# Cross-attention in a four-sublayer kernel: six fp32 products become three fp16 passes each, and a row transfer changes its issuing queue

## The diff under test

Fp16 parts in the second attention, and another queue for the rows of maxima.

Each operand of the six products is scaled by a power of two and held as a high and a low fp16 part; each product is the sum of high·high, high·low and low·high. The powers come from the largest magnitudes of the four weights (read on DVE in the first dense iteration) and of the context (one DVE reduction a sequence in head attention). After each product ACT writes the high part and DVE now writes the low part, so that all banks are freed by DVE. The context is staged in fp32 and split in each iteration, the weights once. The making of ternary chunks is spread over more jobs. The transfer of the rows of maxima is issued by GpSimd instead of ACT.

```diff
...
                     wait(act, maxrow[g + 2], 16 * b)
                 nc.scalar.activation(nrow[g % 2][:], pM[0:3 * G, :], ACT.Copy).then_inc(s["nm_act"], 1)
-                act.wait_ge(s["nm_act"], 4 * b + g + 1)
-                act.dma_start(Qs[MAX_ROW:MAX_ROW + 3, g, :, :], nrow[g % 2][:]).then_inc(maxrow[g], 16)
...
@@ -1016,6 +1015,12 @@
                                                 msrc[:, c:c + 1], 1.0, ALU.mult, ALU.mult)
                     x.then_inc(s["vt_ready"] if c == DK - 1 else s["vcopy"], 1)
+            def max_rows(b, g):
+                pool.wait_ge(s["nm_act"], 4 * b + g + 1)
+                wait(pool, s["b_pe"], 64 * b + 16 * g - 48)
+                pool.dma_start(Qs[MAX_ROW:MAX_ROW + 3, g, :, :], nrow[g % 2][:]).then_inc(maxrow[g], 16)
...
             def body(b, first, last, ending):
                 for g in range(NG):
                     if not last and g < 2:
                         split(b + 1, g, (0,))
+                    if g < NG - 1:
+                        max_rows(b, g + 1)
+                    elif not last:
+                        max_rows(b + 1, 0)
...
+            def context_peak(b):
+                dve.wait_ge(s["cx_in"], 16 * (b + 1))
+                nc.vector.tensor_reduce(ctx_top[:, b:b + 1], cx[:].rearrange("p k d -> p (k d)"), AX.X, ALU.max,
+                                        apply_absolute_value=True).then_inc(s["cx_topped"], 1)
...
@@ -1248,6 +1265,8 @@
                                 v_evac(b + 1, half)
                         if g == 1 and c == 3 and not ending:
                             ln_stats(b + 2)
+                        if g == 2 and c == 1 and not last:
+                            context_peak(b + 1)
...
-        wat = {n: sb("w1" + n, [P, DK, D], F32) for n in ("q", "k", "v", "o")}
+        wat = {n: sb("w1" + n, [P, 2, DK, D], FP16) for n in ("q", "k", "v", "o")}
...
         wf = [hid1[:, i].rearrange("p f t -> p (f t)").bitcast(F32) for i in range(2)]
-        qt = sb("qt", [P, DK, S], F32)
-        kt = sb("kt", [P, DK, S], F32)
-        v = [sb(f"v{h}", [P, SK, D], F32) for h in range(2)]
-        cn = [sb(f"cn{h}", [P, SK, D], F32) for h in range(2)]
-        ct = [sb(f"ct{h}", [P, DK, S], F32) for h in range(2)]
-        pr = [sb(f"pr{h}", [P, SK, D], F32) for h in range(2)]
-        pT = sb("pT", [P, DK, S], F32)
-        oT = sb("oT", [P, DK, S], F32)
+        att = sb("att", [P, 8, DK * S], F32)
+        parts = [att[:, i].bitcast(FP16).rearrange("p (r k n) -> p r k n", r=2, n=S) for i in range(4)]
+        qt, kt, pT, oT = parts
+        v = [att[:, 4 + h].bitcast(FP16).rearrange("p (r k d) -> p r k d", r=2, d=D) for h in range(2)]
+        pr = [att[:, 6 + h].rearrange("p (k d) -> p k d", d=D) for h in range(2)]
+        cn = [sb(f"cn{h}", [P, 2, SK, D], FP16) for h in range(2)]
+        ct = [sb(f"ct{h}", [P, 2, DK, S], FP16) for h in range(2)]
+        WAT = ("k", "v", "q", "o")
+        raw = {n: att[:, 2 * i:2 * i + 2].rearrange("p a n -> p (a n)") for i, n in enumerate(WAT)}
...
@@ -1341,13 +1387,13 @@
         N = len(JOBS)
         assert N % 4 == 0
         ACTS = {"up", "q", "k", "v", "s", "pt", "av", "turn"}
-        DVES = {"up", "s", "down", "wo"}
+        DVES = ACTS | {"down", "wo"}
         def acts(job):
             return job[0] in ACTS
         def dves(job):
-            return job[0] in DVES or (job[0] == "turn" and job[1] != 1)
+            return job[0] in DVES
...
@@ -1392,7 +1438,18 @@
         CHUNKS = 12
         SUM_AFTER = [3, 4, 5, 6, 8, 9, 10, 11, 12, 13, 14, 16]
-        MAKE_BEFORE = {("s", 1, 0, 0): (0, 2), ("s", 1, 1, 0): (2, 10), ("wo", 1, 0, 0): (10, 12)}
+        MAKE_BEFORE = {("s", 1, 0, 0): (0, 2), ("k", 1, 1, 0): (2, 3), ("q", 1, 1, 0): (3, 4), ("pt", 1, 0, 0): (4, 5),
+                       ("v", 1, 1, 0): (5, 6), ("s", 1, 1, 0): (6, 7), ("av", 1, 0, 0): (7, 9), ("av", 1, 1, 0): (9, 11),
+                       ("turn", 2, 0, 0): (11, 12)}
+        TOP_AFTER = {0: "k", 1: "v", 2: "q", 3: "o"}
+        SPLIT_AFTER = {9: "k", 10: "q", 11: "v", 12: "o"}
+        CONTEXT_AFTER = [14, 15, 18, 20]
...
+        def by(kind):
+            if kind in "kv":
+                return kv_scale[:, "kv".index(kind):"kv".index(kind) + 1]
+            return {"q": 1.0 / (XS * D), "pt": 2.0 ** 15, "av": 1.0 / (2.0 ** 15 * D)}[kind]
...
-            for n in ("q", "k", "v", "o"):
-                sp.dma_start(wat[n][:], A[f"a1w{n}t"].rearrange("(k p) e -> p k e", p=P)).then_inc(w_in, 16)
+            for n in WAT:
+                sp.dma_start(raw[n].rearrange("p (k e) -> p k e", e=D),
+                             A[f"a1w{n}t"].rearrange("(k p) e -> p k e", p=P)).then_inc(raw_in[n], 16)
...
@@ -1443,6 +1510,8 @@
             def ternary_chunks():
                 for n in range(CHUNKS):
                     load_chunk(n, False)
+                load_context(0, 2)
+                load_context(0, 3)
...
-            def contexts(it, h):
-                sp.dma_start(cn[h][:], c_src[2 * it + h]).then_inc(c_in[h], 16)
-                sp.dma_start(ct[h][:], ct_src[2 * it + h]).then_inc(c_in[h], 16)
+            def load_context(it, i):
+                wait(sp, ctx_low, 4 * it + i - 1)
+                src = (ct_src, c_src)[i // 2][2 * it + i % 2]
+                sp.dma_start(stage[i % 2][:].rearrange("p (k n) -> p k n", n=src.shape[-1]), src).then_inc(stage_in[i % 2], 16)
             def body(it, last=False):
-                for h in range(2):
-                    wait(sp, made, made_at(it, find("av", 1, h)) - N)
-                    contexts(it, h)
+                load_context(it, 0)
+                load_context(it, 1)
                 if isinstance(it, int) and it == 0:
                     ternary_chunks()
+                else:
+                    load_context(it, 2)
...
             def free(it, n):
                 m = n - 4
                 if m >= 0:
-                    sem_, val = (dve_did, dve_at(it, m)) if turned_by(m) == "dve" else (act_did, act_at(it, m))
+                    sem_, val = dve_did, dve_at(it, m)
                 else:
-                    m += N
-                    sem_, val = (dve_did, dve_at(it, m) - D_PER) if turned_by(m) == "dve" else (act_did, act_at(it, m) - A_PER)
+                    sem_, val = dve_did, dve_at(it, m + N) - D_PER
                 if isinstance(val, int) and val <= 0:
                     return
                 pe.wait_ge(sem_, val)
...
+                first = isinstance(it, int) and it == 0 and h == 0
                 if kind in "qk":
                     if kind == "k":
-                        pe.wait_ge(act_did, turn_count("act", it, 1, h))
-                        if isinstance(it, int) and it == 0 and h == 0:
-                            pe.wait_ge(w_in, 64)
+                        wait(pe, dve_did, turn_count("dve", it, 1, h))
+                    if first:
+                        pe.wait_ge(w_low, {"k": 1, "q": 2}[kind])
                     for e in range(DK):
                         for k in range(DK):
-                            y = nc.tensor.matmul(ps_[:, e // 2, (e % 2) * S:(e % 2 + 1) * S],
-                                                 wat[kind][:, k, P * e:P * (e + 1)], xt[:, k, :],
-                                                 start=(k == 0), stop=(k == DK - 1))
+                            for r, part in ((0, xh), (0, xl), (1, xh)):
+                                y = nc.tensor.matmul(ps_[:, e // 2, (e % 2) * S:(e % 2 + 1) * S],
+                                                     wat[kind][:, r, k, P * e:P * (e + 1)], part[:, k, :],
+                                                     start=(k == 0 and r == 0 and part is xh), stop=(k == DK - 1 and r == 1))
                     return y
                 if kind == "v":
+                    if first:
+                        pe.wait_ge(w_low, 3)
                     for t in range(SK):
                         for k in range(DK):
-                            y = nc.tensor.matmul(ps_[:, t, :], xt[:, k, P * t:P * (t + 1)], wat["v"][:, k, :],
-                                                 start=(k == 0), stop=(k == DK - 1))
+                            for r, part in ((0, xh), (1, xh), (0, xl)):
+                                y = nc.tensor.matmul(ps_[:, t, :], part[:, k, P * t:P * (t + 1)], wat["v"][:, r, k, :],
+                                                     start=(k == 0 and r == 0 and part is xh), stop=(k == DK - 1 and part is xl))
                     return y
                 if kind == "s":
-                    pe.wait_ge(act_did, act_at(it, find("q", 1, h)))
-                    pe.wait_ge(c_in[h], 32 * (it + 1))
+                    pe.wait_ge(dve_did, dve_at(it, find("k", 1, h)))
+                    pe.wait_ge(ctx_low, 4 * it + h + 1)
+                    pe.wait_ge(dve_did, dve_at(it, find("q", 1, h)))
                     for t in range(SK):
                         for n, keys in enumerate((ct[h], kt)):
```

(182 more changed lines are left out.)

12 lines of the change are left out of this document (8 added, 4 removed).

## The computation

```python
x = x + L0_xattn(layernorm(x), ctx_2048, mask, mask, Wq, bq, Wk, bk, Wv, bv)   # 16 heads
x = x + L0_ffn(layernorm(x), weight1, weight2, weight3)                         # NF4 weights, silu gate
x = x + L1_xattn(layernorm(x), mask2, ctx_2048, ctx_2048, wq, wk, wv, wo)       # the part changed
x = x + L1_ffn(layernorm(x), w1, w2, w3)                                        # ternary weights

def L1_xattn(x, mask, k_cache, v_cache, wq, wk, wv, wo):
    q = einsum('bsd,ed->bse', x, wq)
    k = concatenate([k_cache, einsum('bsd,ed->bse', x, wk)], axis=1)
    v = concatenate([v_cache, einsum('bsd,ed->bse', x, wv)], axis=1)
    attn = softmax(einsum('bqd,bkd->bqk', q, k) / sqrt(512), axis=-1)
    return einsum('bqd,ed->bqe', einsum('bqk,bkd->bqd', attn, v), wo)
```

## Baseline

| | before |
|---|---|
| time, median of 3 (lowest to highest) | 1588.51 us (1588.39 to 1589.93) |
| the profiled execution: its own time, its span | 1587.9 us, 1586.1 us |
| PE / PEld busy | 1477.4 us (93%) / 863.7 us (54%) |
| DVE / ACT / POOL busy | 919.3 (58%) / 570.4 (36%) / 255.1 us (16%) |
| mean granted TensorE clock | 0.981 of full speed |
| chain that ended last | PE 68%, DVE 14%, DMA 7%, ACT 5%, ACT's queue 1% |

### Its profile

How to read it: one execution, slowest core, us unless ns; L and a number is a source line. 1 busy time by engine, 2 the same in 40 slices (tenths; PEclk the granted TensorE clock), 3 DMA queues, 4 the chain that set the end, 5 groups by cost and what they waited for, 6 DMA issues and landing times.

```text
span 1586.1 us, 21810 instructions
## 1 busy us (share of the span) xinstructions
PE 1477.4 (93%) x8366; PEld 863.7 (54%) x8366; DVE 919.3 (58%) x1724; ACT 570.4 (36%) x905; POOL 255.1 (16%) x463
## 2 busy tenths in 40 slices
PE   4899899999998999988999998999989999999998
PEld 1344333333333333325677776787767767767776
DVE  9887777778777777864646446303455014571053
ACT  4567266566655566662511111111111211111110
POOL 5023062342624335100000000000000000000000
PEclk9899799999999999999999999999999999999999
DMA  5012223243433333214634011000020000200000
GB/s 169 5 31 84 69 76 108 95 132 96 129 113 122 114 109 111 82 42 177 214 100 126 1 59 49 1 0 1 28 81 1 0 0 28 80 1 1 0 1 27
DMA packets 65917, 105.56 MB, mean 67 GB/s; under 512 B 12527, under 2 KB 37623, under 8 KB 65799
## 3 DMA queue, kind: packets, MB, share of 16 engines
q1 hardware_dynamic: 65335, 103.77, 20.5%
q10 hardware_dynamic: 480, 0.39, 0.1%
HBM read 82.40 MB, written 21.35 MB: 65 GB/s over the span
## 4 chain that ended last, share of the span: by engine, by line
PE 68%; DVE 14%; DMA 7%; ACT 5%; issue 2%; SPq 2%; ACTq 1%; POOL 0%; DVEq 0%; POOLq 0%
PE double L1519 11%; PE double L1533 9%; PE double L1543 7%; PE pV L845 6%; PE level L364 4%; PE level L826 4%; PE double L1582 4%; PE double L1575 3%; PE double L1559 3%; PE double L1550 3%; PE level L835 3%; DMA xres<-in_x 3%; PE pM L780 3%; DVE nmx L1146 3%; PE pM L786 2%
## 5 line engine op out<-in xcount | busy, mean ns | idle before, releaser
L1146 DVE TENSOR_REDUCE nmx<-level 128x1 f32<-128x512 f32 x512 | 322.1, 682 | 62.9 <-PE level L826 62.2
L921 ACT ACTIVATE prob<-level 128x512 f32<-128x512 f32 x512 | 269.4, 602 | 138.5 <-PE level L835 137.3
L835 PE MATMUL level<-Qs,Ks 108*128 108x512 bf16 x512 | 194.7, 383 | 22.1 <-ACT prob L921 21.9
L826 PE MATMUL level<-Ks,Qs 105*128 105x512 bf16 x512 | 201.2, 395 | 8.1 <-DVE nmx L1146 6.1
L1620 ACT ACTIVATE th<-double 128x512 f32<-128x512 f32 x96 | 53.9, 561 | 405.6 <-PE double L1519 209.6
L1519 PE MATMUL double<-x_parts,f0w 128*128 128x256 f16 x1408 | 157.1, 274 | 4.3 <-PEq L501 1.6
L1519 PE MATMUL double<-x_parts,f1w 128*128 128x256 f16 x1408 | 155.2, 273 | 0.0
L364 PE MATMUL level<-prob,x_parts 128*128 128x512 bf16 x540 | 122.5, 384 | 32.8 <-ACT prob L316 14.7
L1519 PEld LDWEIGHTS double<-x_parts,f0w 128*128 128x128 bf16 x1408 | 138.1, 98 | 24.0 <-DVE hid L1717 2.3
L1519 PEld LDWEIGHTS double<-x_parts,f1w 128*128 128x128 bf16 x1408 | 137.7, 98 | 19.2 <-issue 2.3
L1663 POOL TENSOR_TENSOR rstd<-meanvar,halfpow 128x2 f32<-128x2 f32 x22 | 15.2, 689 | 777.9 <-DVE meanvar L1683 777.9
(11 more groups left out here) (174 smaller groups left out, 1878.5 us busy)
## 6 DMA issues: line engine op xcount, KB each, us to landing
scr_q<-qp SPq DMA_DIRECT2D x16, 384.0 KB, 9.1
scr_k<-qp SPq DMA_DIRECT2D x16, 384.0 KB, 3.4
Qs<-scr_q SPq DMA_DIRECT2D x32, 192.0 KB
Ks<-scr_k SPq DMA_DIRECT2D x32, 192.0 KB
hid<-in_f1w1t SPq DMA_DIRECT2D x8, 704.0 KB, 6.2
hid<-in_f1w2t SPq DMA_DIRECT2D x8, 704.0 KB, 4.1
xin<-in_x SPq DMA_DIRECT2D x8, 512.0 KB, 13.1
cx<-in_ctx SPq DMA_DIRECT2D x8, 512.0 KB, 13.3
```

The source lines that it names most:

```text
L826: nc.tensor.matmul(pA[n % 3], Qs[0:MAX_ROW, g, j, P * tt:P * (tt + 1)], Ks[0:MAX_ROW, g, j, :], start=True, stop=True).then_inc(s["a_pe"], 1)
L835: nc.tensor.matmul(pB[n % 3], Ks[:, g, j, P * c:P * (c + 1)], Qs[:, g, j, :], start=True, stop=True).then_inc(s["b_pe"], 1)
L921: nc.scalar.activation(prob[:, c, j, :], pB[(64 * b + 16 * g + 4 * c + j) % 3], ACT.Exp).then_inc(s["exp_done"], 1)
L1146: nc.vector.tensor_reduce(nmx[:, g % 2, u // 4, u % 4:u % 4 + 1], pA[(64 * b + 16 * g + u) % 3], AX.X, ALU.max, negate=True).then_inc(s["m ...
```

## On the chip

The kernel now needs 3.9% less time.

The changed kernel takes 1529.34 us (median of 4, 1524.93 to 1531.47) against 1589.22 us before (median of 4 on the same chip): a ratio of 0.9608, with a 95% interval of 0.9593 to 0.9623, 60 us less. On another chip the same pair gave 0.9621 (0.9601 to 0.9641). The profiled execution took 1524.93 us, the fastest of the four, so the trace shows 63 us less than before (span 1586.1 to 1523.1 us).

The account below looks back on a forecast made before the run. The prediction took PE to bound the dense block, with almost no idle time there. Its terms, -98 + 8 + 12 - 4 = -82 us, gave 1507 us, between 1487 and 1530.

Parts of the forecast that it names:

- fewer passes on PE: Dense block's six products: fp16 passes take 31.8 us a half instead of 44.1, removing 98 us over eight halves.
- shorter cover in the dense block: Ahead of the second feed-forward layer: shorter products hide less of the norm, about 2 us an iteration, 8 in all.
- a crowded first iteration: First dense iteration: DVE, also making ternary chunks, becomes nearly full as weights are bounded and split; 12 us lost.
- head attention: Stage ahead of the dense block: issues leaving ACT gain perhaps 9 us, context reductions give back about 5; net -4.
- the issues that leave ACT: Head attention: 32 issues of 0.73 us leave ACT, 23 us, of which perhaps 9 were on the path.
- the context's reductions: Head attention: eight reductions on busy DVE, about 1.2 us each, give back about 5 us.
- The forecast's rival: Dense block: 48 products each wait about 2.3 us for ACT and DVE passes; about 1613 us, chance of slower 0.04.

## Looking back

### Why the direction and the range held and the gain was smaller than forecast

The forecast was 82 us less, in four terms: fewer passes on PE -98, shorter cover in the dense block +8, a crowded first iteration +12, head attention -4. The kernel became 60 us faster (63 in the two profiles compared here). That the time lay inside the range was partly luck: 1529.34 us is 0.7 us from its upper end of 1530, two of the four executions were above that end, and the median on the other chip was 1530.21 us. The passes gave 18 us less than forecast, and the first iteration took 9 us more, its share of the cover counted; the later iterations took 1 us less, head attention gave 3 us more, and 4 us came from the spread named below.

**Main cause of the gain: three fp16 passes instead of an fp32 product.** A product takes 5.24 us instead of 6.91, and 48 products save 48 x 1.67 = 80 us at most. With a fourth fp16 pass put in, and nothing else changed, the attention stretch of a later iteration rose from 67.4 to 87.85 us, beside 87.24 with fp32, and the kernel took 1601.6 us in one execution. So here an fp32 product costs what four fp16 passes cost. The Trainium skill's page "FP8 and Floating Point Precision", section "TensorE Precision Notes", states that true fp32 is four passes of high and low parts; the trace agrees in time, with 87.24 beside 87.85 us.

**The term that was mis-sized: the passes removed 80 us and not 98.** The prediction added up busy times of groups to 44.1 us a half iteration of fp32 products. From start to start the six products take 6 x 6.91 = 41.5 us. Those busy times overstate them mostly because the score and value products alternate between two operands: each short stretch of one group is counted to the end of its last matmul, which overlaps the next stretch (in the values' product 1.03 us are counted where the next stretch starts after 0.86). The values' two groups stood at 24.6 us each for six products, 8.2 us a product, where 6.91 is the pace. The three-pass side was nearly right, 31.8 us forecast against 6 x 5.24 = 31.4.

**The cover in later iterations was enough.** The prediction feared 2 us an iteration ahead of the second feed-forward layer. In the second iteration of the changed kernel PE waits 0.66 us there, and the attention stretch keeps 19.8 of 20.0 us. DVE is busy 29.9 us of that stretch's 67.4, up from 12.4 of 87, and hides all its low parts. Iterations 2 to 4 gave back 4.6 us in all, 4.0 of them in the feed-forward stretches; those differ by up to 2.4 us between iterations of the kernel with the row transfer alone too, and what sets that was not tried.

**The first iteration cost 23 us, not 12 (14 with its share of the cover).** It became 3.3 us longer than before: 5.7 us more ahead of the first k product, and only 2.4 of attention's 20 us saved. The forecast named the mechanism rightly, a DVE that is nearly full; its size was an estimate, and half of what was measured. In attention, DVE has 31.6 us of ternary work and all the low parts, 62.2 us of 85 in all, in one order, and the order has waits in it. DVE's timeline after, from the point where it turns to the sum for the thresholds:
```profile
811.38 0.15 DVE L1909 TENSOR_REDUCE abs_row<-abs_sum 128x3 f32<-128x12 f32 x1
818.80 0.67 DVE L1911 TENSOR_REDUCE abs_total<-abs_all 128x3 f32<-128x384 f32 x1 [7.26 <-DMA abs_all<-scr_peak]
...
823.21 0.95 DVE L1919 TENSOR_SCALAR f1w<-hid,neg_threshold 128x1408 bf16<-128x1408 f32 x1
824.20 1.68 DVE L1920 SCALAR_TENSOR_TENSOR f1w<-hid,threshold,f1w 128x1408 bf16<-128x1408 f32 x1
825.80 1.22 DVE L1843 TENSOR_REDUCE mx<-double 128x2 f32<-128x1024 f32 x1
```

The scores that `mx` reads were done by about 813 us, and the transposes that need what ACT makes of them waited until 829:
```profile
811.31 1.47 PE L1631 MATMUL double<-att 128*128 128x256 f16 x12
...
829.15 1.94 PE L1639 MATMUL double<-identf,att 128*128 128x128 f32 x8 [5.89 <-ACT att L1714]
```

Before, the same sum took as long (7.46 us), but PE was slower and DVE waited for the scores:
```profile
813.16 0.67 DVE L1752 TENSOR_REDUCE abs_total<-abs_all 128x3 f32<-128x384 f32 x1 [7.46 <-DMA abs_all<-scr_peak]
...
824.60 1.22 DVE L1736 TENSOR_REDUCE mx<-double 128x2 f32<-128x1024 f32 x1 [4.35 <-PE double L1559]
```

What PE waited for after, around the first iteration:
```profile
PE double L1639 <- ACT att L1714: 8.4, 2, 5.9
PE double L1685 <- DVE tops L1865: 3.7, 1, 3.7
PE double L1584 <- DVE x_parts L1809: 2.7, 1, 2.7
PE double L1663 <- DVE att L1847: 2.2, 2, 1.7
PE double L1598 <- DVE hid L1824: 1.8, 1, 1.8
...
PE double L1584 <- DVE bound L1875: 1.4, 1, 1.4
```

The amount of DVE work is the larger part. With the ternary chunks made in 64 of their 1408 columns only, the attention stretch fell from 85.0 to 72.8 us, 12.2 of the 17.6 us that it lies above the 67.4 of later iterations, and the kernel took about 16 us less. With the sum and the first chunks moved behind the maxima, nothing was gained (0.9645 of before against 0.9608): the 5.9 us wait went, and one of 12.8 us came at the next scores. The 5.7 us ahead of attention lie beside PE's waits for the weights' largest magnitudes (3.7 us) and for the scales (1.4 us) and a late hidden part (1.8 us), 6.9 us against 2.1 us of waits there before; that was read from the trace and not tried alone. In a second profile of the changed kernel, on another chip, the same waits stand there, and the first feed-forward layer is 2.8 us longer at a lower granted clock (last section), so in that one the first iteration cost 26 us.

**Head attention gave 7 us, where 4 were forecast, and both of its parts were larger than forecast.** The prediction set 9 us for the issues that leave ACT and 5 us back for the context's reductions. The row transfer alone, put into the kernel before, made it 16.4 us faster (interval 12.7 to 19.9) and head attention 13.0 us shorter in the trace: PE's wait for ACT fell from 21.4 us, in 32 waits beside 32 issues, to 0.8 us. An issue of 0.73 us on a busy ACT seems to hold up an exponential that PE waits for, so most of the 23 us of issues counted. The rest of the change gave back 6 of the 13.0 us. The reductions are 3 to 4 of them: with them narrowed to 64 of 1024 columns the kernel took 4.1 us less and head attention 3.1 us less, and PE's wait on DVE's row maxima fell from 19.5 to 14.9 us. What the remainder is was not tried; PE's wait for DVE's sum with the residual, behind the load of x, grew as well, from 5.6 us before to 8.5 with the row transfer alone and 11.7 in the changed kernel. The dense block starts 10.8 us earlier in the two profiles, but 3.6 of these arose while the quantised weights were made, and are mostly spread between executions: the first copy of the maxima came at 185.9 us in this profile of the changed kernel, at 187.1 in its second, and at 189.5 before. "Trainium Kernel Development and Optimization" in the Trainium skill, section "Key Constraints", states that issuing transfers from several engines saves only the sequencer's issue time; the row transfer's gain of 16.4 us agrees with that, being under the 32 x 0.73 = 23 us that ACT spent on issues.

The sum of the two profiles: -80 for the passes, +23 for the first iteration, +5 for the later ones, -7 for head attention and -4 ahead of it, mostly spread, are -63 us, the difference of the spans. The forecast's rival, a DVE queue that makes each product wait for its splits (1613 us), holds in the first iteration alone, and for a few products there.

### What to carry to other kernels

Take a product's cost from the starts of successive products, not from a group's busy time over its count, above all where groups alternate. When a change makes one engine's jobs shorter, look for the stretch where another engine's in-order queue already holds one-time work: that stretch saves little, whatever the steady ones save. A small transfer issued from an engine that feeds the bottleneck can cost most of its issue time each time; count it against that engine's waits. Measure a stage from its own first instruction: here a third of the dense block's earlier start came from the stage ahead of it, whose time varies between executions.

### What the runs showed of the hardware that was not expected

After a wait PE's granted clock fell. Around the 5.9 us wait of the changed kernel (window, us; busy time of PE, PEld, DVE, ACT, POOL; clock, DMA share, GB/s):
```profile
823.00:829.00 6.00, 0.26 (x3) 0.00 (x0) 4.21 (x5) 1.62 (x5) 0.00 (x0) 0.85 0.68 228
829.00:831.00 2.00, 1.85 (x9) 1.82 (x10) 0.92 (x1) 2.00 (x4) 0.00 (x0) 0.50 0.13 45
831.00:838.00 7.00, 6.79 (x25) 2.55 (x23) 6.93 (x7) 2.05 (x4) 0.00 (x0) 0.78 0.32 103
838.00:845.00 7.00, 6.00 (x55) 5.40 (x56) 6.93 (x6) 0.94 (x1) 0.00 (x0) 1.00 0.59 206
```

When PE resumed, the granted clock was 0.50 of full speed, the 1.2 GHz level, and it was full again from 838 us on. The v product of that stretch took 6.91 us instead of 5.34, and the eight transposes 1.94 instead of 1.04: 2.5 us on top of the wait itself.

Not every wait does this, and the same wait can differ between executions. The stretch with PE's 3.7 us wait for the weights' largest magnitudes, up to the second feed-forward product, in the first profile of the changed kernel and in its second:
```profile
742.48:757.45 14.97, 11.11 (x58) 5.42 (x57) 10.61 (x18) 7.43 (x11) 0.00 (x0) 1.00 0.64 204
```
```profile
746.30:762.64 16.34, 12.30 (x58) 5.67 (x57) 10.59 (x18) 6.70 (x11) 0.00 (x0) 0.90 0.56 178
```

The granted clock was 1.00 in one and 0.90 in the other, which took 1.4 us longer. Over the whole kernel the profiled execution, the fastest of the four, had a mean granted clock of 0.979 and the other three 0.971 to 0.973, so its trace shows the change at its best. What sets this was not tried.
